# Three changes of order and placement in a two-layer conditioned transformer on eight cores

**Trace summary.** How to read it: one execution, slowest core, us unless ns; L and a number is a source line. 1 busy time by engine, 2 the same in 40 slices (tenths; PEclk the granted TensorE clock), 3 DMA queues, 4 the chain that set the end, 5 groups by cost and what they waited for, 6 DMA issues and landing times.

```text
span 473.2 us, 6136 instructions; the slowest of 8 cores (469.3 to 473.2 us)
## 1 busy us (share of the span) xinstructions
PE 443.9 (94%) x2258; PEld 294.0 (62%) x2258; DVE 279.4 (59%) x358; ACT 199.4 (42%) x326; POOL 119.9 (25%) x119
## 2 busy tenths in 40 slices
PE   1999999999999999999989898899999999999996
PEld 1676653333566888888668765334336578888874
DVE  3288745758468836444377778776664467424135
ACT  3271264577348233521563343545673755002110
POOL 6030032124135200200329688442531200000000
PEclk9999999999999999999989898879999999999999
DMA  8878922465236583222052054284522345200002
GB/s 195 255 225 255 206 95 57 101 138 179 89 55 214 97 280 112 90 89 90 7 193 89 1 134 98 47 214 122 103 91 90 113 165 180 75 1 0 1 0 89
DMA packets 31334, 54.86 MB, mean 116 GB/s; under 512 B 3701, under 2 KB 6005, under 8 KB 31306
## 3 DMA queue, kind: packets, MB, share of 16 engines
q1 hardware_dynamic: 30298, 54.40, 40.8%
q10 hardware_dynamic: 1008, 0.08, 0.2%
HBM read 40.71 MB, written 1.05 MB: 88 GB/s over the span
## 4 chain that ended last, share of the span: by engine, by line
PE 64%; issue 15%; DVE 5%; ACT 5%; POOL 4%; POOLq 3%; DMA 2%; DVEq 1%; SPq 0%; ACTq 0%
PE psum L640 9%; PE psum L644 9%; PE psum L641 9%; PE psum L834 6%; PE psum L824 5%; PE psum L842 5%; PE psum L806 4%; PE psum L672 3%; PE psum L674 3%; PE psum L673 3%; POOL sinv L1267 3%; DVE row_max L1202 2%; DMA raw<-in_mod 2%; ACT probs L1025 2%; POOLq L1266 1%
## 5 line engine op out<-in xcount | busy, mean ns | idle before, releaser
L1202 DVE TENSOR_REDUCE row_max<-psum 128x2 f32<-128x1024 f32 x64 | 75.1, 1216 | 21.0 <-PE psum L806 21.0
L1025 ACT ACTIVATE probs<-psum 128x512 f32<-128x512 f32 x128 | 66.1, 603 | 39.6 <-PE psum L824 39.6
L640 PE MATMUL psum<-h_high,w_high 128*128 128x512 f32 (+1 forms) x176 | 69.6, 396 | 1.0 <-ACT h_high L985 0.8
L641 PE MATMUL psum<-h_low,w_high 128*128 128x512 f32 (+1 forms) x168 | 65.5, 390 | 0.0
L644 PE MATMUL psum<-h_high,w_low 128*128 128x512 f32 (+1 forms) x168 | 65.5, 390 | 0.0
L672 PE MATMUL psum<-stacks,qk 128*128 128x512 f32 (+1 forms) x108 | 42.3, 392 | 0.2 <-DVE stacks L486 0.2
L674 PE MATMUL psum<-stacks,qk 128*128 128x512 f32 (+1 forms) x108 | 42.1, 390 | 0.0
L673 PE MATMUL psum<-stacks,qk 128*128 128x512 f32 (+1 forms) x108 | 42.1, 390 | 0.0
L824 PE MATMUL psum<-stacks 98*128 98x512 f32 x128 | 40.9, 440 | 0.3 <-DVE row_max L1202 0.2
L640 PEld LDWEIGHTS psum<-h_high,w_high 128*128 128x128 f32 (+1 forms) x176 | 32.8, 186 | 10.0 <-issue 2.4
L486 DVE TENSOR_TENSOR w_low<-raw,w_high 128x2048 fp32r<-128x2048 f32 (+1 forms) x15 | 34.7, 2316 | 5.9 <-ACT w_high L474 5.5
(11 more groups left out here) (154 smaller groups left out, 734.7 us busy)
## 6 DMA issues: line engine op xcount, KB each, us to landing
stacks<-qk SPq DMA_DIRECT2D x96, 128.0 KB, 2.4
raw<-in_mod SPq DMA_DIRECT2D x11, 1024.0 KB, 5.6
raw<-in_a SPq DMA_DIRECT2D x6, 1024.0 KB, 11.7
raw<-in_down SPq DMA_DIRECT2D x6, 1024.0 KB, 8.0
raw<-in_qk SPq DMA_DIRECT2D x3, 1024.0 KB, 10.4
raw<-in_v SPq DMA_DIRECT2D x2, 1024.0 KB, 8.3
raw<-in_proj SPq DMA_DIRECT2D x2, 1024.0 KB, 8.1
raw<-in_g SPq DMA_DIRECT2D x2, 1024.0 KB, 6.5
```

Of the source, the lines that this page charges most:

```text
L640: pe.matmul(target, sh, mh, start=(i == 0), stop=False)
L641: pe.matmul(target, *((sh, ml) if stage in (None, 2) else (sl, mh)), start=False, stop=False)
L1025: act.activation(probs[:, kt % 2, h, :], bank[b], ACT.Exp, scale=SCALE).then_inc(*exped.post((l, g, kt, h)))
L1202: dve.tensor_reduce(row_max[:, g % 2, heads, qt], psum[:, b:b + 2, :], AX.X, ALU.max).then_inc(*max_read.post((l, g, qt, pair)))
```

**Old kernel.**

| | us |
|---|---|
| time, median of 3 runs | 475.06 (475.05 to 475.61) |
| the profiled execution: its time | 475.25 |
| its span on the slowest core | 473.2 |
| the other cores' spans | 469.3 to 472.8 |
| TensorE (PE) busy | 443.9 (94%) |
| VectorE (DVE) busy | 279.4 (59%) |
| ScalarE (ACT) busy | 199.4 (42%) |
| GpSimd (POOL) busy | 119.9 (25%) |
| scale weights of layer 0 in two halves of 512 KB, issued at 3.1 and 3.6 | 12.7 median from issue to landing |
| PE busy, and granted clock, from 240 to 245 us | 4.08, at 0.66 |

**Computes.**

```python
# layer 0 (layer 1: RMS norm, RMS norm and a 3-D rotary embedding on q and k, SwiGLU)
mod = silu(c) @ w_ada + b_ada
shift_msa, scale_msa, gate_msa, shift_mlp, scale_mlp, gate_mlp = split(mod, 6)
h = ln(x) * (1 + scale_msa) + shift_msa
q, k, v = h @ w_qkv                                  # 16 heads of 32
attn = softmax((q @ k.T) * 32 ** -0.5)               # 512 x 512 for each head
x = x + gate_msa * ((attn @ v) @ w_proj + b_proj)
h2 = ln(x) * (1 + scale_mlp) + shift_mlp
x = x + gate_mlp * (gelu(h2 @ w_fc1 + b_fc1) @ w_fc2 + b_fc2)
```

**Patch.** All four token transposes now stand ahead of the modulation rows. The entry goes chunk by chunk: chunk 0 is modulated once the first half of scale is there, ahead of the second half's copy; ScalarE instead of VectorE makes the high part of chunk 1 of the first weights, and the filler transposes are placed anew. Layer 1's ones are written by two DMAs from a tile of ones instead of a GpSimd memset. The exponentials lie in four buffers instead of two (the two new ones share memory with q and k of groups 0 and 1). In groups 0 and 1 of layer 0, GpSimd adds the exponentials of key tiles 0 and 1 and of tiles 2 and 3, and the product with ones is made from the two results; in the group after them the products with ones stand later.

```diff
--- before.py
+++ after.py
+ADDING = ((0, 0), (0, 1))
+IN_PAIRS = ((0, 0, 1, "pool"), (2, 2, 3, "pool"))
+
+ADDS = {(l, g): IN_PAIRS if (l, g) in ADDING else () for l in range(2) for g in range(NG)}
+SUMMED = {x: (0, 2) if ADDS[x] else (0, 1, 2, 3) for x in ADDS}
...
     s = [("x_in",), ("conditions",), ("consts",)]
     s += [("stats", 0, t) for t in range(TT)]
-    s += [("apply", 0, t) for t in range(TT)] + [("turn", 0, 0), ("turn", 0, 1)]
-    s += [("half_rows", 0, SHIFT_MSA, 0, 4), ("half_rows", 0, SHIFT_MSA, 1, 5), ("turn", 0, 2), ("turn", 0, 3), ("occupy", 12, 7),
-          ("half_rows", 0, SCALE_MSA, 0, 4), ("half_copy", 0, SCALE_MSA, 0, 4), ("occupy", 3, 7),
-          ("high", FIRST, 0, "dve"), ("low", FIRST, 0),
-          ("half_out", 0, SCALE_MSA, 0, 7), ("half_rows", 0, SCALE_MSA, 1, 5), ("half_copy", 0, SCALE_MSA, 1, 5),
-          ("high", FIRST, 1, "dve"), ("low", FIRST, 1), ("occupy", 4, 4),
-          ("half_out", 0, SCALE_MSA, 1, 6), ("high", FIRST, 2, "act"), ("occupy", 9, 4), ("whole", 0),
-          ("modulate", 0, 0), ("high", FIRST, 3, "act"), ("low", FIRST, 2), ("low", FIRST, 3), ("split", FIRST, "chunks")]
-    s += [("modulate", 0, c) for c in range(1, DC)]
+    s += [("apply", 0, t) for t in range(TT)] + [("turn", 0, t) for t in range(TT)]
+    s += [("half_rows", 0, SHIFT_MSA, 0, 4), ("half_rows", 0, SHIFT_MSA, 1, 5),
+          ("half_rows", 0, SCALE_MSA, 0, 4), ("half_copy", 0, SCALE_MSA, 0, 4), ("occupy", 6, 7),
+          ("half_out", 0, SCALE_MSA, 0, 7), ("occupy", 4, 6), ("half_rows", 0, SCALE_MSA, 1, 5),
+          ("high", FIRST, 0, "dve"), ("low", FIRST, 0), ("modulate", 0, 0), ("half_copy", 0, SCALE_MSA, 1, 5),
+          ("high", FIRST, 1, "act"), ("low", FIRST, 1), ("occupy", 6, 4), ("half_out", 0, SCALE_MSA, 1, 6),
+          ("modulate", 0, 1), ("whole", 0), ("high", FIRST, 2, "act"), ("low", FIRST, 2), ("modulate", 0, 2),
+          ("high", FIRST, 3, "act"), ("low", FIRST, 3), ("split", FIRST, "chunks"), ("modulate", 0, 3)]
...
                 if kt or g:
-                    s += [("values", *before), ("sums", *before)]
+                    s += [("values", *before)]
+                now, then = bool(ADDS[l, g]), bool(g and ADDS[l, g - 1])
+                late = then and not now
+                if g and kt == 0 and not then or kt and not now and not late:
+                    s += [("sums", *before)]
+                if then and kt == 1 + late:
+                    s += [("sums", l, g - 1, 2)]
+                if kt == 3 and now:
+                    s += [("sums", l, g, 0)]
+                if kt == 3 and late:
+                    s += [("sums", l, g, i) for i in range(3)]
                 s += ahead[early:]
                 if g:
-                    s += [[("o_copy", l, g - 1), ("inverse", l, g - 1)], [("scale", l, g - 1)],
-                          [], [("o_split", l, g - 1)]][kt]
+                    turn, scaled = (("inverse", l, g - 1), then + late), (("scale", l, g - 1), 1 + then)
+                    s += [("o_copy", l, g - 1)] * (kt == 0) + [x for x, i in (turn, scaled) if i == kt]
+                    s += [("o_split", l, g - 1)] * (kt == 3)
+                if kt == 1:
+                    s += [("add", l, g, *x) for x in ADDS[l, g] if x[2] == kt]
+                if kt == 3:
+                    s += [("add", l, g, *x) for x in ADDS[l, g] if x[2] == kt]
                 s += extras.get((g, kt), [])
-        s += [("values", l, NG - 1, TT - 1), ("sums", l, NG - 1, TT - 1), ("o_copy", l, NG - 1)]
+        s += [("values", l, NG - 1, TT - 1), ("sums", l, NG - 1, 3), ("o_copy", l, NG - 1)]
         s += [("inverse", l, NG - 1), ("scale", l, NG - 1), ("o_split", l, NG - 1)]
...
+        with nc.sbuf_tensor("more_parts", [P, 2, GH, N], F32) as more_parts:
+            pass
...
+        parts = [probs[:, 0, :, :], probs[:, 1, :, :], more_parts[:, 0, :, :], more_parts[:, 1, :, :]]
...
+        def add(engine, l, g, out, a, b, who):
+
+            made = [x for x in ADDS[l, g] if x[2] < b and x[0] == a]
+            engine.wait_ge(*valued.at((l, g, out)))
+            for i in range(2):
+                heads = slice(2 * i, 2 * i + 2)
+                engine.wait_ge(*exped.at((l, g, b, 2 * i + 1)))
+                if made:
+                    if made[0][3] == who:
+                        engine.drain()
+                    else:
+                        engine.wait_ge(*added[made[0][3]].at((l, g, a, i)))
+                engine.tensor_tensor(parts[out][:, heads, :], parts[a][:, heads, :], parts[b][:, heads, :], ALU.add
+                                     ).then_inc(*added[who].post((l, g, out, i)))
+
+        def wait_part_read(engine, l, g, kt):
+
+            engine.wait_ge(*valued.at((l, g, kt)))
+            if kt in SUMMED[l, g]:
+                engine.wait_ge(*summed.at((l, g, kt)))
+            readers = [x for x in ADDS[l, g] if kt in x[0:3]]
+            if readers:
+                engine.wait_ge(*added[readers[-1][3]].at((l, g, readers[-1][0], 1)))
...
+                elif kind == "ones":
+                    sp.wait_ge(*used(("down", 0, LAST[0] // 4)))
+                    r = AROWS - KROWS
+                    for i in range(2):
+                        sp.dma_start(keys[KROWS:AROWS, i, :, :].bitcast(F32).rearrange("p h (k n) -> p (h k) n", n=HD),
+                                     ones[0:r, :].unsqueeze(1).to_broadcast([r, GH * N // HD, HD])
+                                     ).then_inc(*ones_in.post(i))
...
-                    pe.wait_ge(*high_split["dve" if c < 2 else "act"].at((p, c)))
...
-                            pe.wait_ge(*ones_set.at(l))
+                            pe.wait_ge(*(ones_in.at(1) if l else ones_set.at(0)))
...
-                        mm = pe.matmul(bank[O_BANK][HD * h:HD * (h + 1), :], values[:, kt, dims], probs[:, kt % 2, h, :],
+                        mm = pe.matmul(bank[O_BANK][HD * h:HD * (h + 1), :], values[:, kt, dims], parts[kt][:, h, :],
...
-                    if kt == 0:
+                    if kt == SUMMED[l, g][0]:
                         banks.claim(pe, S_BANK, sums_turned, (l, g))
+                    if kt in [x[0] for x in ADDS[l, g]]:
+                        pe.wait_ge(*added[adder(l, g, kt)].at((l, g, kt, 1)))
                     for h in range(GH):
-                        mm = pe.matmul(bank[S_BANK][HD * h:HD * (h + 1), :], ones[:], probs[:, kt % 2, h, :],
-                                       start=(kt == 0), stop=(kt == TT - 1))
+                        mm = pe.matmul(bank[S_BANK][HD * h:HD * (h + 1), :], ones[:], parts[kt][:, h, :],
+                                       start=(kt == SUMMED[l, g][0]), stop=(kt == SUMMED[l, g][-1]))
                     mm.then_inc(*summed.post((l, g, kt)))
...
-                    if kt >= 2:
-                        act.wait_ge(*summed.at((l, g, kt - 2)))
-                    elif g:
-                        act.wait_ge(*summed.at((l, g - 1, kt + 2)))
-                    act.activation(probs[:, kt % 2, h, :], bank[b], ACT.Exp, scale=SCALE
+                    if h == 0 and g:
+                        wait_part_read(act, l, g - 1, kt)
+                    if h == 0 and (g, kt) == (0, 3):
+                        act.wait_ge(*stacked[1].at((l, 1, 2, GH - 1)))
+                    act.activation(parts[kt][:, h, :], bank[b], ACT.Exp, scale=SCALE
                                    ).then_inc(*exped.post((l, g, kt, h)))
...
-                    if c < 2:
+                    if c == 0:
...
-                    dve.wait_ge(*summed.at((l, g, TT - 1)))
+                    dve.wait_ge(*summed.at((l, g, SUMMED[l, g][-1])))
...
-                elif kind == "ones":
-
-                    pool.wait_ge(*used(("down", 0, LAST[0] // 4)))
-                    pool.drain()
-                    pool.memset(keys[KROWS:AROWS, :, :, :].bitcast(F32), 1.0)
-                    pool.drain().then_inc(*ones_set.post(1))
...
+                elif kind == "add":
+                    add(pool, *step[1:])
```

More of the change, by code:

```diff
@@ L381, in build_program @@
         cond_in, tables_in, stored = signal("cond_in", 16), signal("tables_in", 16), signal("stored", 16)
-        gate_in, bias_in = signal("gate_in", 16), signal("bias_in", 16)
+        gate_in, bias_in, ones_in = signal("gate_in", 16), signal("bias_in", 16), signal("ones_in", 16)
         stacked = [signal(f"stacked{i}", 16) for i in range(2)]
@@ L410, in build_program @@
         o_scaled = {"dve": signal("o_scaled_dve"), "pool": signal("o_scaled_pool")}
+        added = {"pool": signal("added_pool")}
         acc_read, hid_ready, gated = signal("acc_read"), signal("hid_ready"), signal("gated")
@@ L499, in o_engine, with adder @@
             return "dve" if g == NG - 1 else "pool"
+        def adder(l, g, out):
+            return next(x[3] for x in ADDS[l, g] if x[0] == out)
+        def add(engine, l, g, out, a, b, who):
[18 more added lines that the diff above has]
```

(3 more changed lines are left out.)

**Effect.** New time over old: 0.9885, so faster.

The kernel after takes 470.14 us (median of four executions) against 475.06 us. The ratio is 0.9885, with a 95% interval of 0.9865 to 0.9905: 4.9 us at the median, about 1%. Everything else in this document goes by the executions in which no die's cores had lost clock: three of the kernel after's four (469.81 to 470.39 us, median 469.90), and two of four for the entry alone, so that it has no interval.

The account below looks back on a forecast made before the run. TensorE was taken to bound the kernel in all three places, or to wait in a chain it carries on. Gains of 2.0, 2.2 and 2.0 us sum to 6.2 of 475.06: 468.9 us, range 465.8 to 472.6.

Parts of the forecast that it names:

- The entry, forecast at 2.0 us: Kernel start: without twelve fillers, scale rows run at about 16 us, not 19.02; ScalarE's added cast returns some; gain 2.0.
- The attention, forecast at 2.2 us: Layer 0's attention: sixteen products with ones become twelve, 3.4 us, less a stall in group 2; gain 2.2 us.
- a stall in group 2: Layer 0's attention: tile 2's exponentials wait until group 1's last product with ones has read their buffer; about 1 us.
- Layer 1's entry, forecast at 2.0 us: Before layer 1's first product: without the memset, TensorE's 2.34 us idle and part of the slow clock go; gain 2.0.
- The sum, forecast at 6.2 us: Whole kernel: gains at the entry, attention and layer 1 total 6.2 us of 475.06, giving 468.9 us.
- The rival of a slower time: Attention: GpSimd's adds slow VectorE's maxima and come late, eight key tiles lose 1 us each: 476.5 us; slower 0.05.

Follow-up runs that it names:

- the entry alone: Kernel before with only the change's edits of the entry's steps, ScalarE making chunk 1's high part: 473.89 and 473.68 us.
- the three kernels with one part each: Kernel before with only layer 1's ones by DMA (471.66 us), only the entry's order (473.89 and 473.68), or only four buffers, adds and moved products (473.36).

**Why the prediction was right, and which sizes were off.**

The prediction was 468.9 us, within 465.8 to 472.6, faster; measured were 470.14 us. Direction and range held. The main cause of the outcome is that work and waits were taken off TensorE, which was 94% busy, in three places that do not overlap. The largest is the memset that became a DMA, 3.3 us; the dropped products with ones gave 1.9, the entry 1.6. These are differences of stages in profiled executions; the mean spans of all executions of the three kernels with one part each fell by 3.1, 1.6 and 1.1 us.

**The entry, forecast at 2.0 us: 1.6.** The reason given was that a filler stretch, not the landing of the weights, held the scale rows, and that ScalarE's added cast would hand some back. The first half holds: on the slowest core of the kernel before, the first half of the scale weights, issued at 3.06 us, took 11.7 us to land, so it was there at 14.8 and was used at 19.0. With the entry's order alone the first product came 2.6 us earlier and the first scores 1.6. Of the 1.0 us handed back, 0.3 was in ScalarE's work over the chunks, as forecast; but on six of eight cores this was only 0.1, and most of the rest was one core on which ScalarE stood 1.37 us for the load that its added cast needs. The remaining 0.7 was not foreseen: 0.4 us because ScalarE stood at the value weights' load with the copies of q and k behind it (with that split moved behind them the 0.6 us which it cost in the changed kernel were gone), and some 0.3 where the row of maxima landed late. Work that starts earlier met transfers that had not moved as far: in the changed kernel the first product came 3.1 us earlier, that row landed 1.1 earlier.

**The attention, forecast at 2.2 us: 1.9.** The working was four products with ones at 0.86 us, less a stall in group 2. With this part alone layer 0's attention fell from 57.7 to 55.8 us. The stall was named at its place and sized at about 1 us; it took 1.26, and 0.25 was lost in two tiles beside it. The adds took 4.7 us a pair, against 5 forecast, and were never late. With four buffers and no adds the time did not change (ratio 1.0005), so it is the dropped products that count.

**Layer 1's entry, forecast at 2.0 us: 3.3.** This is the term of the sum that was mis-sized most. The 1.9 us of idle time were seen. But the clock after it was counted as partly lost again, on the argument that ScalarE would next wait for the value weights' load. It did not wait: in the run with the DMA alone no idle time stands ahead of that split. With the memset kept and eleven more fillers in the gap, the granted clock from 240 to 245 us was 1.00 instead of 0.66 and the stage up to the scores shrank by 1.3 us, so the clock alone was worth that much.

**The sum, forecast at 6.2 us: 5.8 in the mean of the cores, 4.9 to 5.6 in the time.** Over 28 executions of the kernel before and three of the kernel after, the mean span fell from 471.1 to 465.4 us, the slowest core from 473.5 to 468.0 and the time from 475.6 to 470.0; the 4.9 us are the difference of the two medians above. The three parts' 3.1, 1.6 and 1.1 us add up to the same 5.8. By these, the forecast was 1.1 us too small for layer 1's entry and 0.6 and 0.9 too large for the attention and the entry; that the sum came out within 0.4 is in part luck. The parts' times alone add up to more, about 8 us, since their slowest cores stood 1.6 to 1.8 us above the mean, against 2.4 in the kernel before and 2.7 in the one after; why was not found.

The prediction also took silently that what holds for a core holds for the slowest. In the one profiled execution of the changed kernel this looks broken: on the slowest core a row of maxima of 8 KB took 8.96 us to land, TensorE stood 1.85 us and then ran at a clock of 0.50 for nearly 10 us, and it ended at 468.4 us. But another core, without that wait, ended at 467.5, and over all executions the slowest core fell by 5.5 us and the mean by 5.8. ScalarE waited for that row on 12 of 40 cores in the profiled kernels with the old entry and on 10 of 16 in the changed kernel and the one with the new entry alone. That the new order causes it more often is likely by these counts, not shown; that it sets the time in most executions is not shown either.

**The rival of a slower time**, adds that slow VectorE and come late, did not come about: VectorE's reductions take 1216 ns on average in both profiles. Its price of 476.5 us is also 0.4 below what eight tiles at 1 us, less the 6.2 of the forecast, come to (476.9).

**What to carry to other kernels.**

A small operation on one engine can hold a critical one on another: look for an instruction whose duration is many times that of its like (2.26 us for 4 columns) and ask what ran beside it. Price an idle time of TensorE by two terms, the wait and the clock after it, and find the second by putting fillers into the gap. When an early stage is made faster, list the transfers that land within it and just after it: in each of the three profiled executions with the new entry, the slowest core was one of the two that had waited longest for the late row. And compare the slowest core over many executions before a difference between two single profiles is explained.

**What the runs showed of the hardware.**

- A GpSimd memset of 2 partitions x 4096 took 3.51 us, and a VectorE scaling of 128x4 beside it 2.26 instead of 0.17.
- The reverse stands in the kernel before with eleven more fillers ahead of layer 1's first product. Timeline:

```profile
247.31 2.28 DVE L486 TENSOR_TENSOR w_low<-raw,w_high 128x2048 fp32r<-128x2048 f32 x1
...
247.48 2.24 POOL L1265 TENSOR_SCALAR sinv<-ssum 128x16 f32<-128x16 f32 x1 [8.22 <-DVE ssum L1189]
```

  GpSimd's operation on 16 columns, 0.27 us at the median of its eight in that run, ended 0.13 us after VectorE's. The Trainium skill, page "SBUF — State Buffer", section "Who interferes with whom", says that a VectorE instruction with two SBUF inputs contends with a GpSimd one that reads SBUF, and that a reduction never does on trn2; the trace agrees in both, as the reductions from PSUM beside 4.7 us of adds kept their 1216 ns, and one of 128x512 from SBUF, issued at 259.86 within a GpSimd operation (257.64 to 260.65), its 0.69 us.
- In one execution of the changed kernel, the same 8 KB row, issued at 53.0 us on one core and at 53.6 on another, landed after 9.0 us on the one, holding ScalarE until 62.0, and after 4.8 on the other, where nothing waited for it.
- An idle time of 1.85 us of TensorE was followed by a clock of 0.50 for nearly 10 us on one core. The price is not proportional to the wait: at the same place, idle times of 2.7 and 4.5 us (with the value weights split later) were each followed by 0.50 for under 4 us, and idle times of 1.7 us (with the fillers) and 1.75 us (with the later split) by no fall.
